# Graph layers and a mixture of experts on one core: transposes ahead of the neighbouring product, and small expert blocks with a transposed first product

### What is the reference?

```python
x = x + L0_gnn(layernorm(x))   # weighted sum of x[src] by dst, two 256x256 products, row normalised
x = x + L0_ffn(layernorm(x))   # shared MLP 256-256-128-256, 4 experts 256-128-64-256, top 2 by gate
x = x + L1_gnn(layernorm(x))   # mean of edge_attr by src; relu([x, mean, u] @ W1 + b1) @ W2 + b2, 512 hidden
x = x + L1_ffn(layernorm(x))   # 8 experts, top 2:
#   h = relu(x @ W1[e].T + b1[e])      256 -> 1024
#   y = h @ W2[e].T + b2[e]            1024 -> 256
#   out += combine[..., e] * y
```

### What does the change do?

In the first dense part the transposes that open a piece of work (the first two tiles of `gnn`, those of `ffn`, those of `part`) are issued before the last tile's product, or the last hidden product, of the piece ahead, and VectorE's and ScalarE's work is reordered to match. The transposes of the gate coefficients come before the experts' second products, the product with the biases comes first in its sum, and each expert pair is waited for by itself.

In the small blocks the first product has the weights as its stationary operand and the tokens as its moving one, so the hidden layer comes out with hidden units on partitions, in pieces of 128 x 128; the copy and the 8 transposes of it are gone, and the bias and relu read PSUM directly. The second product alternates between two PSUM banks. The number of blocks is 21 instead of 22, and the loops no longer prepare blocks beyond the last.

```diff
@@ -59,10 +59,9 @@
 W = 2 * P
 NWIDE = -(-(2 * NP - NX * (W - 1)) // W)
 NBLK = (2 * NP - NWIDE * W + NX * (P - 1)) // P
-NBLK += NBLK % 2
 NTAB = NWIDE + 2 + NBLK + 2
 SPARE = NBLK + 2 - (2 * NP - NWIDE * W) // P
-assert NWIDE % 2 == 0 and SPARE * P >= 2 * W and W == D
+assert NWIDE % 2 == 0 and NBLK % 2 == 1 and SPARE * P >= 2 * W and W == D
 CAP = NP + P
...
                         last.then_inc(s_a5, 1)
-                    def part_out(c, g):
+                    def part_out(c, g, deviation):
                         w = len(CHAINS[c]) * P
                         for m in range(4):
+                            if m == 2 and deviation:
+                                deviation3(c, g + 1)
                             act.wait_ge(s_h5, nth(c, g) * 4 + m + 1)
                             nc.scalar.activation(h1[:, m, columns(c)], psum[:, 4 * c + m % 2, 0:w], ACT.Copy).then_inc(s_hc5, 1)
                         act.wait_ge(s_hc5, nth(c, g) * 4 + 4)
...
@@ -978,9 +979,10 @@
                         if g < NG:
                             squares(0, g)
                         if g:
-                            part_out(0, g - 1)
+                            part_out(0, g - 1, g < NG)
+                        else:
+                            deviation3(0, g)
...
-                    def gnn(c, g):
+                    def gnn(c, g, ahead=False):
...
-                        transposes(0)
-                        transposes(1)
+                        if ahead:
+                            transposes(0)
+                            transposes(1)
+                            return
                         if g:
                             pe.wait_ge(s_x2, 2 * nth(c, g - 1) + 2)
                         for i in range(n):
+                            if i == n - 1 and g:
+                                pe.wait_ge(s_t1c, tiles_to(c, g) + n)
+                                part_turn(c, g - 1)
                             products(i)
                             if i + 2 < n:
                                 transposes(i + 2)
@@ -1065,10 +1073,14 @@
                                 last = nc.tensor.transpose(psum[:, 4 * c + bank + i // 2, at:at + P], yr[:, k, j * P:(j + 1) * P], ident[:, :])
                             if i == 1 or i == len(CHAINS[c]) - 1:
                                 last.then_inc(signal, 1)
+                    def part_turn(c, g):
+                        pe.wait_ge(s_a5, nth(c, g) + 1)
+                        turn(c, 0, s_t5)
+                    def ffn_turn(c, g):
+                        pe.wait_ge(s_y, nth(c, g) + 1)
+                        turn(c, 2, s_t2)
                     def ffn(c, g):
                         n, w, b = len(CHAINS[c]), len(CHAINS[c]) * P, 4 * c
-                        pe.wait_ge(s_y, nth(c, g) + 1)
-                        turn(c, 2, s_t2)
                         pe.wait_ge(s_yT, 2 * nth(c, g) + 2)
                         for i, k in enumerate(CHAINS[c]):
                             for j in range(2):
...
                         last.then_inc(s_h2, 1)
+                        pe.wait_ge(s_cf, nth(c, g) + 1)
+                        for i, k in enumerate(CHAINS[c]):
+                            last = nc.tensor.transpose(psum[0:5, b + 3, i * P:(i + 1) * P], cf[:, k, :], ident[:, :])
+                        last.then_inc(s_cT, 1)
                         for q in range(2):
                             pe.wait_ge(s_h1c, nth(c, g) * 6 + 5 + q)
                             for j in range(2):
                                 last = nc.tensor.matmul(psum[j * (P // 2):(j + 1) * (P // 2), b + 1 + q, 0:w], w2e[:, 2 * q + j, :],
                                                         h1[:, 2 + 2 * q + j, columns(c)], start=True, stop=True)
                             last.then_inc(s_h2, 1)
-                        pe.wait_ge(s_cf, nth(c, g) + 1)
-                        for i, k in enumerate(CHAINS[c]):
-                            last = nc.tensor.transpose(psum[0:5, b + 3, i * P:(i + 1) * P], cf[:, k, :], ident[:, :])
-                        last.then_inc(s_cT, 1)
                         pe.wait_ge(s_cTc, nth(c, g) + 1)
                         for q in range(2):
                             pe.wait_ge(s_h2c, nth(c, g) * 3 + q + 1)
                             nc.tensor.matmul(psum[:, b + q, 0:w], pair[:, q, :], cfT[0:4, columns(c)], start=True, stop=True).then_inc(s_gbr, 1)
                         pe.wait_ge(s_h2c, nth(c, g) * 3 + 3)
-                        pe.wait_ge(s_h2g, nth(c, g) * 2 + 2)
                         for i, k in enumerate(CHAINS[c]):
+                            if i == n - 1:
+                                if c == 0:
+                                    gnn(1, g, ahead=True)
+                                elif g + 1 < NG:
+                                    ffn_turn(0, g + 1)
+                            nc.tensor.matmul(tile_of(c, 2, i), cfT[:, k * P:(k + 1) * P], b3[:, :], start=True, stop=False)
                             for m in range(3):
-                                nc.tensor.matmul(tile_of(c, 2, i), h2[:, m, k * P:(k + 1) * P], w3[:, m, :], start=m == 0, stop=False)
-                            last = nc.tensor.matmul(tile_of(c, 2, i), cfT[:, k * P:(k + 1) * P], b3[:, :], start=False, stop=True)
+                                if i == 0 and m:
+                                    pe.wait_ge(s_h2g, nth(c, g) * 2 + m)
+                                last = nc.tensor.matmul(tile_of(c, 2, i), h2[:, m, k * P:(k + 1) * P], w3[:, m, :], start=False, stop=m == 2)
                             if i == 1 or i == n - 1:
                                 last.then_inc(s_y3, 1)
                     def part(c, g):
                         w, b = len(CHAINS[c]) * P, 4 * c
-                        pe.wait_ge(s_a5, nth(c, g) + 1)
-                        turn(c, 0, s_t5)
                         pe.wait_ge(s_tc5, 2 * nth(c, g) + 2)
                         for m in range(4):
                             if m >= 2:
                                 pe.wait_ge(s_hc5, nth(c, g) * 4 + m - 1)
+                            if m == 3:
+                                if c == 0:
+                                    ffn_turn(1, g)
+                                elif g + 2 < NG:
+                                    gnn(0, g + 2, ahead=True)
                             for j in range(2):
                                 last = nc.tensor.matmul(psum[:, b + m % 2, 0:w], gw1[:, j, m, :], yT[:, j, columns(c)], start=j == 0, stop=j == 1)
                             last.then_inc(s_h5, 1)
+                    gnn(0, 0, ahead=True)
                     for g in range(NG + 1):
                         if g < NG:
                             gnn(0, g)
+                        if g == 0:
+                            ffn_turn(0, g)
+                        elif g == NG:
+                            part_turn(0, g - 1)
                         if g:
                             part(0, g - 1)
                             ffn(1, g - 1)
                         if g < NG:
                             ffn(0, g)
                             gnn(1, g)
+                        if g == 0:
+                            gnn(0, g + 1, ahead=True)
+                        elif g == NG:
+                            part_turn(1, g - 1)
                         if g:
                             part(1, g - 1)
...
                         if g:
                             turned(1, 2, 2 * nth(1, g - 1), s_t2, s_yT)
                             shifted(1, g - 1)
                             gates(1, g - 1)
-                            ffn_sums(1, g - 1)
+                            ffn_sums(1, g - 1, (0,))
                         if g < NG:
                             turned(0, 2, 2 * nth(0, g), s_t2, s_yT)
                         if g:
+                            ffn_sums(1, g - 1, (1,))
                             first_stats(1, g - 1)
                         if g < NG:
                             shifted(0, g)
@@ -1262,15 +1296,19 @@
                             first_rstd(1, g - 1)
                         if g < NG:
                             gates(0, g)
-                            ffn_sums(0, g)
+                            ffn_sums(0, g, (0,))
                             gnn_columns(1, g, range(2))
+                            ffn_sums(0, g, (1,))
                             first_stats(0, g)
                             gnn_columns(1, g, range(2, 3))
-                            first_rstd(0, g)
                         if g:
                             turned(1, 0, 2 * nth(1, g - 1), s_t5, s_tc5)
                         if g < NG:
+                            first_rstd(0, g)
                             gnn_rows(1, g)
+                            if g + 1 < NG:
+                                gnn_columns(0, g + 1, range(2))
+                            gnn_rstd(1, g)
                     dve.sem_inc(s_add, RING)
```

(147 more changed lines are left out.)

23 lines of the change are left out of this document (12 added, 11 removed).

### What does the profiler show before the change?

How to read it: one execution, slowest core, us unless ns; L and a number is a source line. 1 busy time by engine, 2 the same in 40 slices (tenths; PEclk the granted TensorE clock), 3 DMA queues, 4 the chain that set the end, 5 groups by cost and what they waited for, 6 DMA issues and landing times. The chain is left out here.

```text
span 3250.7 us, 47816 instructions
## 1 busy us (share of the span) xinstructions
PE 2596.5 (80%) x11569; PEld 1979.0 (61%) x11570; DVE 1435.1 (44%) x3608; ACT 980.1 (30%) x2365; POOL 1832.5 (56%) x1905
## 2 busy tenths in 40 slices
PE   0555666666666588988898889999968999999998
PEld 0344444544555455555555589995657888888765
DVE  6322224888853233233332289994651222222232
ACT  4766333333333133333333300004531111111222
POOL 4777777777777777777777777600553222222221
PEclk9877786888888788789887899998978999999999
DMA  6333333333333221122112277543554444444454
GB/s 214 99 105 105 105 105 125 105 105 105 105 105 104 70 75 60 62 75 82 65 58 73 84 206 231 160 130 129 201 170 119 115 101 117 115 104 112 138 162 131
DMA packets 219432, 376.55 MB, mean 116 GB/s; under 512 B 49013, under 2 KB 147294, under 8 KB 218335
## 3 DMA queue, kind: packets, MB, share of 16 engines
q0 software_dynamic: 83072, 157.64, 18.4%
q1 hardware_dynamic: 78348, 157.58, 14.6%
q10 hardware_dynamic: 57940, 60.49, 6.5%
HBM read 293.58 MB, written 81.97 MB: 116 GB/s over the span
## 5 line engine op out<-in xcount | busy, mean ns | idle before, releaser
L339 POOL DMA_INDIRECT arena<-xn_rows,arena x784 | 742.8, 947 | 249.7 <-issue 223.3
L900 POOL DMA_INDIRECT sorted_edges<-arena x768 | 744.0, 969 | 245.8 <-issue 238.0
L669 PE MATMUL psum<-arena 128*128 x1984 | 605.7, 469 | 344.9 <-ACT arena L404 317.6
L669 PEld LDWEIGHTS psum<-arena 128*128 128x128 f32 x1984 | 453.7, 236 | 496.6 <-issue 418.7
L404 ACT ACTIVATE arena<-arena 128x256 f32<-128x256 f32 x784 | 333.9, 496 | 561.4 <-DMA arena<-xn_rows,arena 561.4
L1142 PE MATMUL psum<-arena,acc 128*65 128x128 f32 x2720 | 312.8, 276 | 15.9 <-DVE arena L1287 15.7
L1142 PEld LDWEIGHTS psum<-arena,acc 128*65 128x65 f32 x2720 | 296.8, 138 | 32.2 <-DVE arena L1287 23.7
L1716 PE MATMUL psum<-xr 128*128 128x256 f32 x1344 | 300.0, 382 | 1.0 <-DVE xr L1926 1.0
L1727 PE MATMUL psum<-arena,xr 128*128 x1344 | 297.0, 379 | 0.0
L1716 PEld LDWEIGHTS psum<-xr 128*128 128x128 f32 x1344 | 257.4, 192 | 37.0 <-DVE xr L1926 1.4
L571 DVE TENSOR_TENSOR acc<-acc,psum 128x256 f32 x248 | 103.2, 416 | 397.4 <-PE psum L669 397.3
(11 more groups left out here) (306 smaller groups left out, 3331.0 us busy)
## 6 DMA issues: line engine op xcount, KB each, us to landing
xr<-in_f_W_dram SPq DMA_DIRECT2D x66, 1024.0 KB, 5.0
acc<-sorted_edges ACTq DMA_DIRECT2D x340, 132.0 KB
arena<-in_attr_dram SPq DMA_DIRECT2D x28, 924.0 KB
arena<-xn_rows,arena POOLq DMA_INDIRECT x784, 2.7
sorted_edges<-arena POOLq DMA_INDIRECT x784
arena<-hidden_parts SPq DMA_DIRECT2D x7, 1792.0 KB
arena<-dispatched SPq DMA_DIRECT2D x42, 265.0 KB, 2.8
arena<-in_f_W_dram SPq DMA_DIRECT2D x8, 1024.0 KB, 9.8
```

Of the source, the lines that this page charges most:

```text
L339: pool.indirect_dma_start(out=rows[:, c, :], out_offset=None, in_=xn_d, in_offset=bass.IndirectOffsetOnAxis(ap=idx[:, c:c + 1], axis=0)).t ...
L669: last = nc.tensor.matmul(psum[:, bank(u), 0:D], hot[:, u, c, :], rows[:, ds(slots[k] + c, 1), :].squeeze(1), start=c == 0, stop=c == RUN - 1)
L900: pool.indirect_dma_start(out=edges_d, out_offset=bass.IndirectOffsetOnAxis(ap=pos_i[:, c:c + 1], axis=0), in_=stage[:, q % 2, c % SC, :], ...
```

### How fast was the old version?

| | |
|---|---|
| profiled execution: its time, its span | 3252.4 us, 3250.7 us |
| mean granted clock of TensorE, share of full speed | 0.885 |
| TensorE busy | 2596.5 us (80%) |
| first dense part | about 1096 to 1869 us |
| granted clock in 50 us windows from 1100 to 1850 us | 0.66 to 1.00 |
| edge sums by source node (L1142) | 1881 to 2198 us, 2720 instructions, 312.8 us busy, clock 1.00 |
| small expert blocks | 3056 to 3251 us, clock 1.00 up to 3200 us |
| TensorE waits for VectorE's copies in the dense part | 67.2 us (20.1 + 13.9 + 12.0 + 11.3 + 9.9) |
| four instructions of L1075, 128 x 128 weights and 4 moving columns, at 1516.38 us | 0.54 us to the next instruction |
| LDWEIGHTS 128 x 128 f32 of L1716, L1727 | 192 and 190 ns mean of one |
| GpSimd's last scatter L900 | 2073.85 us |

### What did the forecast say?

Both changed places were taken as bound by TensorE: 3338 - 50 (dense pauses) - 25 (clock) - 20 (small blocks) = 3243 us, taken a little less as 3235 us, range 3185 to 3290.

### Did it help?

The edit saved 3.0% of the run time.

The changed kernel takes 3185.49 us (median of 4 runs, 3185.1 to 3186.21), the kernel before, in its four runs beside it, 3323.39 us (3290.81 to 3341.06). The ratio is 0.9698, with a 95% interval of 0.9641 to 0.9755; like the ratios of the experiments it leaves out disturbed runs of the kernel before, and so lies nearer to 1 than the ratio of the two medians, 0.959. The four runs of the kernel before spread over 50 us, the changed one's four over 1.1 us.

What follows compares the result with a forecast made beforehand.

Steps and rivals of the forecast that it cites:

- The ceiling: Edge sums: the third segment waits for GpSimd's last scatter, so only some 35 us of the dense part's gain reach the end.
- The dense part's gain: First dense part: transposes put before the last product hide most TensorE waits, 50 us, plus 25 us from fewer half-clock stretches.
- the clock's term: First dense part: fewer pauses should mean fewer stretches at half clock, given only 25 us, uncertain.
- The reason given for the small figure: First dense part: the trace shows slow stretches at a full TensorE as well, so the clock was given only 25 us.
- The forecast for the median run: Whole kernel: 3338 - 50 - 25 - 20 = 3243 us, with the ceiling further off; taken a little less, 3235 us.
- The prediction's figure for the profiled execution: Whole kernel, profiled execution: 3251 - 35 - 20 = 3196 us, the rest of the dense gain becoming a new wait.
- The forecast for them: Small expert blocks: 22 blocks and the extra first product become 21 blocks, 12 to 29 us less, say 20.
- The way to the other side: Small blocks 25 us more from 190 ns weight loads, lower clock eating the dense gain: about 3350 us; slower 0.03.

### Why the prediction held, and where its sizes were off

**What made the kernel faster.** Two things that add up, since they lie behind one another. The small expert blocks take 28 us less. The first dense part takes 163 us less, but the edge sums behind it can't end before GpSimd's last scatter and what is summed after it, so only 43.5 us of that are left in the profiled execution. With the whole waiting for the scatters taken out, the kernel took 3114.32 us, 71 us less, of which 55 us are the earlier start of the second dense part and 16 us its shorter run. Against the slower runs of the kernel before, the same change saves more, up to 155 us. A lower clock in the dense part would explain that, since the end of the sums no longer depends on that part, but those runs were not traced.

**The new order is one way to the cap, not the only one.** The kernel before, with nothing but useless transposes put into the pauses of its dense part, took 3212.86 us, and its sums ended at 2155.5 us: the same cap, 1.4 us later. The 27 us that it lacks are, to within 1 us, the small blocks' gain. So the 103 us by which the reordered dense part is shorter still than the filled one bought nothing at the end.

**The ceiling was right, and it decided the result.** The prediction worked out that the edge sums' third segment waits for GpSimd's last scatter, that this leaves some 35 us of the dense part's gain, and that the profiled execution would then span 3196 us. It spanned 3184.5 us. The ceiling was shown four times. With useless transposes that made the dense part 89 us longer, the sums ended 2 us later and the time did not rise. With the transposes ahead of the expert layers put back, and the dense part 38 us longer, the time was 3185.24 us. With the scatters' wait taken away, the sums ended at 2035.4 us instead of 2154.1 us. With the segments cut so that 68 instead of 84 items stand behind the last scatter, they ended 15.2 us earlier. The 35 us should have been 43.5 us: 5 us are that GpSimd happened to be done that much earlier, which is luck, and the other 3.5 us are the error of the estimate.

**The dense part's gain was mis-sized, the clock's term above all.** The prediction counted 50 us for TensorE's pauses in the dense part and 25 us for a higher clock, uncertain. Measured in the profiles, the pauses shrank by 70 us (92 to 22 us idle), and the time at the lower clock from about 247 to 73 us, of which half is loss: some 87 us. The two make 157 of the 163 us. The reason given for the small figure, that slow stretches also stood where TensorE was full, was misread: such a stretch can stand behind the pauses that bring it. In the kernel before, TensorE waited 0.9 and 2.3 us at 1505 and 1514 us, and the clock was at 0.50 from 1520 to 1525 us with TensorE fully busy. What showed that pauses are the cause is the kernel before with its pauses filled by useless transposes: 469 instructions more, no product moved, and the dense part 60 us shorter, its clock 0.93 instead of 0.84. And pauses needn't be long: the 14 waits of at most 0.9 us, 12.7 us in all, that came back with the transposes ahead of the expert layers went with a clock of 0.91 instead of 0.94 and made the dense part 38 us longer. The Trainium skill, in "TensorE: Matmul & The Clock Gate", section "A second HAM failure mode: psum-queue depth-cycling", describes another kernel in which TensorE idles briefly between groups of products and its clock swings between the two levels; by that section, the dense part of this kernel should swing too, and the trace agrees, with 0.66 from 1300 to 1350 us and 1.00 from 1350 to 1400 us in the kernel before.

**Why the middle of the forecast was too high.** The forecast for the median run, 3243 us and rounded to 3235 us, took the ceiling to lie further off than the dense part's 75 us of gain. With a gain of 163 us that is not so. The profiled run of the changed kernel reaches the ceiling with 53 us of waiting to spare, and the other three runs lie within 1.1 us of it, so they most likely do too. The prediction's figure for the profiled execution, 3196 us, was thus nearer for all runs than its forecast. The measured 3185.49 us lies in the range, 3185 to 3290 us, by half a microsecond, and that is luck: the forecast was 50 us too high. The small spread by itself is no proof of the ceiling: the kernel before with the new small blocks alone, whose dense part still swings, spread over 9.5 us, and variants of the changed kernel that reach the ceiling spread over up to 30 us. In seven runs of the kernel before, the time and the mean granted clock of the whole span go together, from 3250.86 us at 0.889 to 3346.27 us at 0.859. In which stage those runs lost it was not traced; in the kernel with the new small blocks alone this part took 790.8 instead of 772.4 us, at 0.82 instead of 0.84, so the 86 us between the profiled and the median run before stay unexplained.

**The small blocks.** The forecast for them was 12 to 29 us, taken as 20; measured 28.4 us. It hung on what one instruction of 128 columns with new weights costs, 109 to 135 ns. It cost 112 ns, against 107 ns for 128 columns of the first product before (3.44 us for 8 instructions of 512), so new weights for every 128 columns cost 5 ns each, although one load lasts 192 ns in the trace. A block takes 7.24 us instead of 7.98 us. The second product takes 3.46 us as before, so its alternating between two banks shows no gain. With two blocks more, the blocks took 14.2 us longer, 7.1 us each. Of the 28 us about half, 21 x 0.74 = 15.5 us, are the transposed product; the dropped 22nd block, 8.0 us, and the dropped first product behind it, 3.4 us, are most of the rest.

**The way to the other side did not open.** The prediction's way to a slower kernel, about 3350 us, needed short products held at the 190 ns of a weight load, and a denser order of the dense part that lowers the clock. The products took 112 ns, and the clock rose from 0.84 to 0.94.

### What carries over to other kernels?

Before counting a gain in one stage, look in the next stages for what they wait for from engines that the change doesn't touch: here GpSimd's scatters, with a fixed 1.27 us each, capped 163 us of gain at 43.5 us, and the cap could be read from the trace before. Once such a cap binds, the way on is to shrink what has to follow the last arrival: cutting the segments so that 16 items fewer stand behind the last scatter brought the end of the sums 15 us forward for one changed line. In this kernel's dense part, pauses of TensorE of a microsecond or less cost more than themselves: 12 us more of them made it 38 us longer. If a stage's mean clock lies between the two levels, fill its pauses with useless transposes as a test: in the dense part that raised the clock from 0.84 to 0.93, while one filled wait at the head of the second dense part changed nothing that could be told from its swings.

### What was not expected of the hardware?

- Useless work made a stage shorter: 469 more TensorE instructions, 772.4 to 712.4 us.
- Filling one pause need not shorten its stage. At the head of the second dense part, filling a wait of 4.4 us only put off the fall of the clock by some 7 us, and the stage kept its length, 254.5 us against 254.8 us.
- The second dense part ran in several lengths over thirteen profiled kernels in which it is the same code: 239.6 to 239.8 us in four of them, 248.9 us in one, 254.5 to 255.1 us in five, then 262.2, 263.3 and 266.3 us, with clocks from 0.88 to 0.77. That is 27 us, as much as the small blocks' whole gain. What picks the length stays open.
- GpSimd's step behind its last scatter began between 2070.4 and 2078.2 us in the thirteen profiled kernels, whatever TensorE did beside it. The Trainium skill, in "GPSIMD Engine Reference", section "8. Key points", calls GpSimd the only option for indirect and gather DMAs; all such DMAs of these kernels are on it, and no run here tried another engine.
